# TensorE's maxima matmul behind a group's first sums, VectorE's tile scans one group earlier

**Trace summary.** How to read it: one execution, slowest core, us unless ns; L and a number is a source line. 1 busy time by engine, 2 the same in 40 slices (tenths; PEclk the granted TensorE clock), 3 DMA queues, 4 the chain that set the end, 5 groups by cost and what they waited for, 6 DMA issues and landing times.

```text
span 5234.9 us, 107059 instructions
## 1 busy us (share of the span) xinstructions
PE 4436.7 (85%) x20495; PEld 3178.9 (61%) x20496; DVE 4184.0 (80%) x9994; ACT 2518.0 (48%) x6986; POOL 2827.9 (54%) x2941
## 2 busy tenths in 40 slices
PE   1978999999988889999999878899999999336998
PEld 0446667776764467677777644677677776224676
DVE  2549999999978789999999888799999998683344
ACT  0116666666640156666666501566666665332221
POOL 1127777777741277777777511777777776012111
PEclk9989999999999999999999999999999999557999
DMA  7458888888863388888888643888888887333221
GB/s 170 143 144 255 256 253 254 250 256 254 258 192 131 138 256 253 251 254 254 257 254 253 199 141 129 253 253 256 253 252 251 252 257 224 98 109 117 93 79 43
DMA packets 564105, 1079.08 MB, mean 206 GB/s; under 512 B 115447, under 2 KB 355891, under 8 KB 564016
## 3 DMA queue, kind: packets, MB, share of 16 engines
q0 software_dynamic: 246160, 805.26, 49.4%
q1 hardware_dynamic: 317856, 272.91, 17.7%
HBM read 957.81 MB, written 124.42 MB: 207 GB/s over the span
## 4 chain that ended last, share of the span: by engine, by line
issue 23%; PE 22%; DVE 22%; POOL 22%; DMA 7%; DVEq 2%; ACT 1%; SPq 1%; POOLq 0%; ACTq 0%
POOL s_ring L798 21%; PE psQ L996 5%; DVE s_W L1469 5%; DMA s_ring<-kv_dram,s_idxb 4%; PE psQ L572 4%; PE psA L1080 4%; PE psQ L1024 2%; PE psT L586 2%; PE psA L586 2%; DVE s_prod L1389 1%; DVE s_ring L1344 1%; DVE s_ring L1345 1%; DMA s_W<-meta_dram 1%; DVE s_prod L1395 1%; DVE s_M L1446 1%
## 5 line engine op out<-in xcount | busy, mean ns | idle before, releaser
L798 POOL DMA_INDIRECT s_ring<-kv_dram,s_idxb x2640 | 2568.9, 973 | 933.8 <-issue 841.7
L1080 PE MATMUL psA<-s_W,s_G 128*128 128x272 f32 x5280 | 1420.6, 409 | 118.7 <-DVE psA L1482 112.2
L1024 PE MATMUL psQ<-s_qring,s_OH 128*128 128x264 f32 x5280 | 1422.6, 402 | 85.1 <-DVE s_prod L1395 47.2
L1024 PEld LDWEIGHTS psQ<-s_qring,s_OH 128*128 128x128 f32 x5280 | 938.9, 193 | 297.0 <-issue 102.0
L1080 PEld LDWEIGHTS psA<-s_W,s_G 128*128 128x128 f32 x5280 | 905.3, 191 | 351.8 <-issue 161.0
L1389 DVE TENSOR_TENSOR s_prod<-psQ,s_ring 128x1024 f32<-128x1024 f32 x660 | 804.8, 1219 | 270.0 <-DMA s_ring<-kv_dram,s_idxb 118.9
L1469 DVE TENSOR_TENSOR s_W<-s_ring,s_PP 128x256 f32<-128x256 f32 x2640 | 947.1, 421 | 33.8 <-PE psA L1080 11.9
L855 ACT ACTIVATE s_G<-s_iota_r,s_ndl 128x128 f32<-128x128 f32 x2640 | 864.5, 391 | 10.7 <-PE psA L1004 10.7
L1404 DVE TENSOR_REDUCE s_alpha<-s_prod 128x32 f32<-128x1056 f32 x660 | 827.0, 1253 | 23.6
L908 ACT ACTIVATE s_acc<-psA x1320 | 518.0, 392 | 554.2 <-PE psA L1067 533.7
L870 ACT ACTIVATE s_OH<-psG 128x512 f32<-128x512 f32 x660 | 394.6, 598 | 620.5 <-PE psG L1013 620.5
(11 more groups left out here) (252 smaller groups left out, 4275.4 us busy)
## 6 DMA issues: line engine op xcount, KB each, us to landing
s_qring<-qx_dram SPq DMA_DIRECT2D x1320, 132.0 KB
s_ring<-kv_dram,s_idxb POOLq DMA_INDIRECT x2640, 3.7
qx_dram<-s_ring POOLq DMA_DIRECT2D x75, 521.0 KB, 4.4
kv_dram<-s_ring POOLq DMA_DIRECT2D x75, 512.0 KB, 3.2
s_G<-qx_dram SPq DMA_DIRECT2D x75, 257.0 KB, 2.8
s_ring<-slots_dram SPq DMA_DIRECT2D x8, 2056.0 KB, 8.8
s_res<-res_dram SPq DMA_DIRECT2D x165, 64.5 KB
slots_dram<-s_zt POOLq DMA_DIRECT2D x4, 2064.0 KB, 28.2
```

Source lines behind the costliest of these rows:

```text
L798: pool.indirect_dma_start(kv[:, an.r, t, :], None, kv_dram, bass.IndirectOffsetOnAxis(ap=idxb[:, an.r, t:t + 1], axis=0)).then_inc(kv_in[a ...
L1024: last = pe.matmul(psQ[:, j, 0:QW], OH[:, j, :], qring[:, 2 * x.i + h, :], start=True, stop=True)
L1080: last = pe.matmul(here, G[:, q.r, q.i * J + j, :], W[:, q.half, j, :, :].rearrange("p h w -> p (h w)"), start=False, stop=True, skip_grou ...
```

**Timings so far.**

| | before |
|---|---|
| median of 3 executions (lowest to highest) | 5227.49 us (5226.73 to 5229.02) |
| profiled execution, its own time | 5236.58 us |
| profiled execution, span | 5234.9 us |
| PE busy, whole span | 4436.7 us (85%) |
| DVE busy, whole span | 4184.0 us (80%) |
| ACT busy, whole span | 2518.0 us (48%) |
| POOL busy, whole span | 2827.9 us (54%) |
| PE / DVE / POOL busy, 1000 to 1100 us (inside the first layer's edge loop) | 92.01 / 92.61 / 74.39 us |
| granted TensorE clock there | 1.00 |

**Computes.**

```python
def transformer_conv(x, src, dst, edge_attr, p, heads, d):   # 8 heads of 32
    ...
    kj = k[src] + e
    vj = v[src] + e
    alpha = jnp.einsum('ehd,ehd->eh', q[dst], kj) / jnp.sqrt(jnp.asarray(d, x.dtype))
    m = jax.ops.segment_max(alpha, dst, num_segments=n)
    m = jnp.where(jnp.isfinite(m), m, 0.0)
    ex = jnp.exp(alpha - m[dst])
    denom = jax.ops.segment_sum(ex, dst, num_segments=n)
    w = ex / (denom[dst] + EPS)
    out = jax.ops.segment_sum(w[:, :, None] * vj, dst, num_segments=n)
    ...
```

**Change tried.** In a batch's group 0, TensorE issues `maxima_up` after the first half of `add_up` instead of after the first half of `expand_q`. VectorE issues `maxima_2` in group 0, between `edge_term` and `reduce_scores`, instead of at the head of group 1. No instruction is added or removed.

```diff
--- before.py
+++ after.py
@@ -1089,12 +1089,12 @@
                         turn_G(quad(i + 1))
                         add_up(old, 0, banks)
                         clear_other(old, 0, banks)
+                        if i == 0:
+                            maxima_up(batch(-1))
                         add_up(old, 1, banks)
                         if i == 1:
                             subtract_maxima(batch(-1))
                         expand_q(quad(i + 1), 0)
-                        if i == 0:
-                            maxima_up(batch(-1))
                         if i == QB - 1:
                             turn_scores(batch(0))
                         clear_other(old, 1, banks)
@@ -1484,12 +1484,12 @@
 
                 def body(quad, batch):
                     for i in range(QB):
-                        if i == 1:
-                            maxima_2(batch(-1))
                         scores(quad(i))
                         if i == 1:
                             maxima_3(batch(-1))
                         edge_term(quad(i))
+                        if i == 0:
+                            maxima_2(batch(-1))
                         reduce_scores(quad(i))
                         if i == 1:
                             maxima_4(batch(-1))
```

**Outcome.** The edit cost 0.79% of the run time.

| | before | after |
|---|---|---|
| median (lowest to highest) | 5228.26 us (5226.73 to 5229.69) | 5268.92 us (5263.43 to 5271.55) |
| ratio to before, 95% interval | | 1.0079 (1.0067 to 1.0092) |
| profiled execution, its own time / span | 5236.58 / 5234.9 us | 5263.43 / 5261.7 us |
| POOL busy, whole span | 2827.9 us | 2938.0 us |
| DVE busy, whole span | 4184.0 us | 4160.5 us |

The account below looks back on a forecast made before the run. The prediction took GpSimd's gathers to bound the edge loops. With VectorE's work unchanged in sum and TensorE's wait off the path, it expected minus 0 to 5 us from better packing: 5224 us, range 5198 to 5238 us.

Parts of the forecast that it names:

- the loop that GpSimd closes: Edge loops, weighing through gather and maxima back to weighing: same VectorE instructions in sum, so the change nets near nought.
- 0.973 us for every gather: GpSimd's gathers back to back: 0.973 us each plus mostly 0.30 us gaps, so sixteen need 20.4 us a batch.
- GpSimd sets the pace: Edge loops: gathers occupy 2568.9 us busy plus 933.8 us idle, 21.2 us for each of 165 batches.
- The slack worked out for it: GpSimd's gathers: about 0.86 us a batch left over, 142 us in all, some 42 us a real wait for weighing.
- TensorE's wait isn't on the path: TensorE's tile-scan wait, 105.3 us in 162 batches, goes without gain; it stops again at the subtraction of the maxima.
- The faster rival: TensorE's 0.65 us a batch reaches the loop until GpSimd stops it: minus 42 us, 5185 us; faster by over 0.2%: 0.29.
- the scans, moved one group up, only lengthen VectorE's wait for the same keys: VectorE's four scan instructions: work not shortened; behind them it still waited 0.31 us for gathered keys.
- The slower rival: Group 0's weighing, 0.6 us later, delays TensorE's sums, 0.1 us a batch stays: 5244 us; slower by over 0.2%: 0.13.

**Why the prediction was wrong.**

The prediction was no change, 5224 us with a range of 5198 to 5238; measured were 5268.92 us against 5228.26, a ratio of 1.0079 (1.0067 to 1.0092).

**The main cause.** GpSimd's gathers became longer because the moved tile scans put VectorE into an unbroken stream. Two short scans (8 x 16 values) follow each other without a wait, the sum of the scores (L1404) is queued behind them with nothing left to wait for, and the four weighing multiplications (L1469) behind the sum. In that stream a GpSimd gather that begins during the multiplications isn't let in between two of them, as it is otherwise, but is held until the last has ended, and needs 0.82 us more. A few that begin up to 0.13 us before the first multiplication are held as well. 121 gathers took 1.3 to 2.4 us instead of 0.95, all gathers together 110.2 us more, GpSimd's idle time fell by 65.8 us, and the rest, 44 us, is the loss, as the gathers set the pace of the edge loops. With one wait added behind the scans, nothing moved back, the kernel took 1.0001 times the time of before (0.9991 to 1.0010); with the wait between the two scans instead, 0.9988 (0.9978 to 0.9999). With two such scans without a wait in three of the four groups of the kernel before, it took 1.0356 times.

**The step that failed** is the one that says: the loop that GpSimd closes (weighing, gather, landing, scores, maxima, weighing) holds the same VectorE instructions in sum. So it does, but the sum was made with 0.973 us for every gather. The gather's length isn't its own: it depends on what VectorE runs beside it, and the change altered that. The mean rose to 1.015 us. The trace of before had a sign of it that the prediction passed over. The median gather was 946 ns and the mean 973, and in the timeline gathers of 1.03 to 1.15 us stood beside VectorE's multiplications: 71 us of extra time were there already, 67 of them in gathers that fell on the weighing.

**That GpSimd sets the pace** was right, and is why 110 us of longer gathers became 44 us of time and not nothing. The slack worked out for it, 142 us in all, of it 42 us real waits for the weighing, was of use in the other direction: it took up 66 of the 110 us. The 142 us were somewhat too many, as 24.0 us of GpSimd's idle time stood ahead of the first gathers of the three loops.

**That TensorE's wait isn't on the path** was right within about 6 us. The 105.3 us that it had waited for the tile scans went, and it waited 125.6 us for the later scans, ahead of the subtraction (which stands in TensorE's group 1, not in the same group, as the prediction had it). That wait is gone as well in the two kernels that keep the whole change and add one wait beside the scans, and without the long gathers they took 1.0001 and 0.9988 times the time of before. The faster rival, that TensorE's 0.65 us a batch reaches the loop, asked for 5185 us, a ratio of 0.992, and falls with them. The kernel with TensorE's half alone (0.9998) doesn't bear on it, as TensorE still waited there, 132.0 us.

**That the scans, moved one group up, only lengthen VectorE's wait for the same keys** was wrong as a mechanism, though it gave nearly the right time for the scans themselves. It was read from one batch; in the trace of before VectorE waited for keys behind the scans in 74 of 165 batches, 35.2 us in all, and in 87 it went straight on. With the scans in the new place and a wait behind them, all its waits for keys were 122.8 us instead of 118.9. What grew was GpSimd's wait for the weighing, from 67.9 to 130.9 us, and its idle time at the gathers as a whole by 19.4 us. That the ratio was 1.0001 all the same is in part luck, as the gathers fell otherwise on the multiplications there and took 17.2 us less. In the change itself the wait for keys was 218.4 us, as it now held the delay of the long gathers too.

**The slower rival** gave 5244 us, from a later weighing of group 0 that holds up TensorE's sums. The sign was right, but the loss came another way: with a wait behind the scans the weighing came 0.2 us later still, and the time was that of before. A later weighing did cost GpSimd something there, the 19.4 us of idle time just named.

What it rests on in the chip was only argued, not isolated. Both the gather (its indices lie in SBUF, the on-chip memory) and a weighing multiplication (both inputs lie there) read that memory, and the 121 long gathers end 0.825 us after the last multiplication's end, within 2 ns (standard deviation). The Trainium skill, SBUF — State Buffer, section "Who interferes with whom", states that a VectorE instruction with two SBUF inputs contends with a GpSimd instruction that reads SBUF, and that whoever comes first keeps the shared port for its whole instruction. The trace of before agrees: gathers that begin during a multiplication are held to the end of one, and end 0.82 us after it. With the stream the trace differs: gathers were held over up to four multiplications, and 22 of them although they had begun up to 0.13 us before the first; before the change, gathers that began up to 0.1 us ahead of the first multiplication of group 0 ran undisturbed, in 0.95 us. Why two scans without a wait between them have this effect on the sum and on the four multiplications behind it stays open; only the conditions were tried, not the mechanism.

**What to carry to other kernels.**

Where gathers issued by GpSimd set the pace, their length is a quantity to predict, not a constant: before a VectorE instruction is moved, look at which of its instructions with two on-chip inputs run beside the gathers, and at whether a wait still stands between the instructions ahead of them. If a change slows a kernel although nothing was added, compare the durations of single instructions of the same shape; the maximum behind an unchanged median (1291 against 2364 ns), and a shift of 14 ns in another engine's multiplications, pointed to the cause where the waits showed only its effect. A wait that looks idle can be worth keeping: here one at the right place gave back the whole 0.8%. And before a wait is said to be behind an instruction in every batch, count in how many: here it was 74 of 165.

**What the runs showed of the hardware that was not expected.**

- A VectorE instruction of one and the same shape has more than one duration, by what is in flight ahead of it: the sum of 128 x 1056 values took 1253 ns behind a wait that had just been met, 1243 ns queued behind one scan, and 1218 ns queued behind two scans that had no wait between them; the multiplication of 128 x 256 values took about 420 ns in the first two cases and 403 to 407 ns in the third.
- In the slower form a gather gets in between two multiplications (it ends 0.82 us after the end of one); in the faster form it doesn't, even where it began up to 0.13 us before the first of four, and took up to 2364 ns.
- One extra scan of 8 x 16 values in three of four groups cost nothing (0.9998) where the next instruction was waiting for another one anyway. A wait for it cost 0.45%, and a pair of scans with no wait 3.6%.
